# Retention scores: three split products as one contraction of 48 rows, laid out by DMAs through DRAM

## The edit

The high and low parts of q and k of each batch are written to DRAM (four DMAs) and read back (six DMAs) so that the 24 rows of one head hold high, low, high of q against high, high, low of k, two heads to a block of 48 rows, two such blocks on the partitions 0 and 64. The k blocks stand in `BIG`, which GpSimd sets to zero at the start, with the 128 columns of one stationary tile 8 elements apart. Each score block is then one matmul on 48 rows. The expansion of k on VectorE and ScalarE is gone. `QP`, the parts of q, moves to the two slots of `YN`.

```diff
 
 UNITS = [(0, TB), (TB, TB), (2 * TB, TB), (3 * TB, TB // 2), (3 * TB + TB // 2, TB // 2)]
 NU = len(UNITS)
+PAIR_ROWS = 64
+SPLIT_WRITES, SPLIT_READS = 4, 6
 OT_AT = {8: 0, 12: 1, 16: 2, 18: 3, 19: 4}
 XO_AT = {9: 0, 13: 1, 17: 2, 19: 3, 20: 4}
 X3_AT = {10: 0, 14: 1, 18: 2, 20: 3, 21: 4}
...
             eng.wait_ge(bank_full[place[key]], number[key])
 
 
+        qs, ks = [nc.dram_tensor(f"{n}_dram", [NB, P, 3, T], BF16, kind="Internal").ap()
+                  for n in ("qsplit", "ksplit")]
         rows = nc.dram_tensor("rows_dram", [N, D + 2 * NE], F32, kind="Internal").ap()
         ys = nc.dram_tensor("ys_dram", [TOPK * N, D], F32, kind="Internal").ap()
 
...
 
 
         H2P = HT[:].bitcast(BF16).rearrange("p (b w n) -> p b w n", b=NB, w=2)
-        QP = QT[:].bitcast(BF16).rearrange("p (w n) -> p w n", w=2)
-        KE = BIG[:].bitcast(BF16).rearrange(
-            "p (w c j s) -> p w c j s", w=2, j=HJ, s=CS)
+        QP = YN[:].rearrange("p s c -> p (s c)").bitcast(BF16).rearrange("p (s w n) -> p s w n", s=2, w=2)
+        QS = QT[:].bitcast(BF16).rearrange("p (b g n) -> p b g n", b=2, g=4)
+        KE = BIG[:].bitcast(BF16).rearrange("p (b g m c) -> p b g m c", b=NB, g=4, c=TC)
         KP = YG[:].rearrange("p s c -> p (s c)").bitcast(BF16).rearrange("p (s w n) -> p s w n", s=2, w=2)
         VP = Hb[:].rearrange("p t d -> p (t d)").bitcast(BF16).rearrange("p (w t d) -> p w t d", w=2, d=D)
         PP = PB[:].rearrange("p s c -> p (s c)").bitcast(BF16).rearrange("p (w s c) -> p w s c", w=2, c=512)
...
             return bass.AP(base.tensor, base.offset, [list(base.ap[0]), [chunk, SC // 2], [D + 2 * DH, NPAIR],
                                                       [1, DH]])
 
+        def stacked(a, hh=None):
+
+            at = PAIR_ROWS * a
+            return slice(at, at + 2 * 3 * DH) if hh is None else slice(at + 3 * DH * hh, at + 3 * DH * (hh + 1))
+
+        def by_chunk(ap):
+            return ap.rearrange("p (c s) -> p c s", s=CS)
+
+        def across_chunks(ap):
+
+            return ap.rearrange("p (s c) -> p c s", c=TC)
+
+        def by_pair(dram, b, a):
+
+            return dram[b].rearrange("(a g q) w n -> a (q w) g n", a=2, g=4)[a]
+
         def low_made(eng, n):
 
             eng.wait_ge(sem("plo_pool" if n % 2 else "plo_ready"), n // 2 + 1)
...
             for k in range(TOPK):
                 sp.dma_start(ys[N * k:N * k + N, :].rearrange("(p t) d -> p t d", p=P), X1[:]).then_inc(
                     sem(f"ys_zeroed{k}"), 16)
+
+            for b in range(NB):
+                sp.wait_ge(sem("q_ready"), b + 1)
+                sp.wait_ge(sem("qlo_ready"), b + 1)
+                sp.wait_ge(sem("k_ready"), b + 1)
+                sp.wait_ge(sem("klo_ready"), b + 1)
+                sp.dma_start(qs[b, :, 0:2, :], QP[:, b % 2, :, :]).then_inc(sem("splits_stored"), 16)
+                sp.dma_start(qs[b, :, 2, :], QP[:, b % 2, 0, :]).then_inc(sem("splits_stored"), 16)
+                sp.dma_start(ks[b, :, 0:3:2, :], KP[:, b % 2, :, :]).then_inc(sem("splits_stored"), 16)
+                sp.dma_start(ks[b, :, 1, :], KP[:, b % 2, 0, :]).then_inc(sem("splits_stored"), 16)
+                sp.wait_ge(sem("splits_stored"), 16 * SPLIT_WRITES * (b + 1))
+                if b == 0:
+                    sp.wait_ge(sem("ke_zero"), 1)
+                else:
+                    sp.wait_ge(sem("stacked"), 16 * SPLIT_READS * b)
+                if b >= 2:
+                    filled(sp, ("s", SB * (b - 1) - 1, HG - 1))
+                for a in range(2):
+                    sp.dma_start(QS[stacked(a), b % 2], by_pair(qs, b, a)).then_inc(sem("stacked"), 16)
+                    for hh in range(2):
+                        sp.dma_start(KE[stacked(a, hh), b, :, CS * hh:CS * (hh + 1), :].rearrange(
+                            "p g m c -> p g (m c)"), by_pair(ks, b, a)[3 * DH * hh:3 * DH * (hh + 1)]).then_inc(sem("stacked"), 16)
 
             sp.wait_ge(sem("av_done"), NB * TC)
             sp.dma_start(EW1, ew1).then_inc(sem("in_ew"), 16)
...
         def _(pool):
             nc.gpsimd.memset(VZ, 0.0).then_inc(sem("vz_zero"), 1)
             nc.gpsimd.memset(X1[:], 0.0).then_inc(sem("x1_zero"), 1)
+            nc.gpsimd.memset(BIG[:], 0.0).then_inc(sem("ke_zero"), 1)
             nc.gpsimd.memset(idx[:], FAR).then_inc(sem("idx_blank"), 1)
             pool.wait_ge(sem("vz_zero"), 1)
 
...
             PARTS = ((0, 0), (0, 1), (1, 0))
 
             def scores(u):
-                pe.wait_ge(sem("kexp_ready"), u // SB + 1)
-                pe.wait_ge(sem("kexp_act"), u // SB + 1)
-                pe.wait_ge(sem("qd_ready"), u // SB + 1)
+                b = u // SB
+                pe.wait_ge(sem("stacked"), 16 * SPLIT_READS * (b + 1))
                 for g in range(HG):
                     key = ("s", u, g)
                     room(pe, key)
-                    rows32 = slice(32 * g, 32 * g + 32)
                     for i in range(SC):
-                        at = slice(CS * (SC * u + i), CS * (SC * u + i + 1))
+                        c = SC * u + i
                         for r in range(2):
-                            for wk, wq in PARTS:
-                                last = nc.tensor.matmul(bank(key)[:, (2 * i + r) * CS:(2 * i + r + 1) * CS],
-                                                        KE[rows32, wk, SC * u + i, 2 * r:2 * r + 2, :].rearrange(
-                                                            "p j s -> p (j s)"),
-                                                        QP[rows32, wq, at], start=(wk == wq == 0), stop=(wk == 1))
+                            last = nc.tensor.matmul(bank(key)[:, (2 * i + r) * CS:(2 * i + r + 1) * CS],
+                                                    KE[stacked(g // 2), b, 2 * (g % 2) + r, :, c % TC],
+                                                    QS[stacked(g // 2), b % 2, 2 * (g % 2) + r,
+                                                       (c % TC) * CS:(c % TC + 1) * CS],
+                                                    start=True, stop=True)
                     done(key, last)
 
             def chunk_states(u):
...
                     pe.wait_ge(sem("yn_ready"), b - 1)
                 y = ybank[b % 2][:, (c % TC) * CS:(c % TC + 1) * CS]
                 if c % TC:
+                    pe.wait_ge(sem("qd_ready"), b + 1)
                     pe.wait_ge(sem("state_ready"), state_number(c - 1) + 1)
                     nc.tensor.matmul(y, SM[:, (c - 1) % 4, :], QD[:, c * CS:(c + 1) * CS], start=True, stop=False)
                 pe.wait_ge(sem("vz_ready"), 8 * (u + 1))
...
             rms_rstd(3)
             for b in range(NB):
                 filled(act, ("q", b))
-                nc.scalar.copy(QP[:, 0, toks(b)], bank(("q", b))[:]).then_inc(sem("q_ready"), 1)
+                if b >= 2:
+                    act.wait_ge(sem("splits_stored"), 16 * SPLIT_WRITES * (b - 1))
+                nc.scalar.copy(QP[:, b % 2, 0, :], bank(("q", b))[:]).then_inc(sem("q_ready"), 1)
                 filled(act, ("k", b))
-                if b >= 2:
-                    act.wait_ge(sem("kexp_ready"), b - 1)
-                    act.wait_ge(sem("kexp_act"), b - 1)
-                nc.scalar.copy(KP[:, b % 2, 0, :], bank(("k", b))[:]).then_inc(sem("k_ready"), 1)
+                nc.scalar.copy(across_chunks(KP[:, b % 2, 0, :]), by_chunk(bank(("k", b))[:])).then_inc(
+                    sem("k_ready"), 1)
                 if b + 2 < NB:
                     h_T(b + 2)
                 filled(act, ("v", b))
                 nc.scalar.copy(VP[:, 0, tiles(b), :], by_tile(bank(("v", b))[:])).then_inc(sem("vhi_ready"), 1)
                 nc.scalar.copy(V[:, tiles(b), :], by_tile(bank(("v", b))[:])).then_inc(sem("v_ready"), 1)
-
-                act.wait_ge(sem("k_ready"), b + 1)
-                act.wait_ge(sem("klo_ready"), b + 1)
-                for w in range(2):
-                    last = nc.scalar.activation(KE[:, w, TC * b:TC * b + TC, HJ - 1, :],
-                                                KP[:, b % 2, w, :].rearrange("p (c s) -> p c s", s=CS), ACT.Copy,
-                                                scale=const("quad", HJ - 1, 1))
-                last.then_inc(sem("kexp_act"), 1)
 
             def group_rstd(b):
                 act.wait_ge(sem("gn_var"), b + 1)
...
             for b in range(NB):
                 filled(dve, ("q", b))
                 dve.wait_ge(sem("q_ready"), b + 1)
-                tt(QP[:, 1, toks(b)], bank(("q", b))[:], QP[:, 0, toks(b)], ALU.subtract).then_inc(sem("qlo_ready"), 1)
+                if b >= 2:
+                    dve.wait_ge(sem("splits_stored"), 16 * SPLIT_WRITES * (b - 1))
+                tt(QP[:, b % 2, 1, :], bank(("q", b))[:], QP[:, b % 2, 0, :], ALU.subtract).then_inc(
+                    sem("qlo_ready"), 1)
+                filled(dve, ("k", b))
+                dve.wait_ge(sem("k_ready"), b + 1)
```

(15 more changed lines are left out.)

## The program it belongs to

```python
def _retnet_scan(q, k, v, gamma):
    def step(S, qkv_t):
        q_t, k_t, v_t = qkv_t
        S = gamma[None, :, None, None] * S + k_t[..., :, None] * v_t[..., None, :]
        o_t = jnp.einsum('bhd,bhde->bhe', q_t, S)
        return (S, o_t)
    ...
q = (h @ Wq.T).reshape(Bx, Tx, H, d)
k = (h @ Wk.T).reshape(Bx, Tx, H, d)
v = (h @ Wv.T).reshape(Bx, Tx, H, d)
y = _retnet_scan(q, k, v, jax.nn.sigmoid(gamma))
y = _group_norm(y, gn_w, gn_b).reshape(Bx, Tx, Dx)
```

## The kernel as it stood

| | us |
|---|---|
| median of 3 runs | 343.48 |
| lowest and highest run | 338.9, 343.68 |
| the profiled execution's own time | 338.93 |
| its span, first to last instruction | 337.0 |
| busy: TensorE matmul, weight load | 255.9, 195.6 |
| busy: VectorE, ScalarE, GpSimd | 232.3, 137.6, 143.3 |

### Its profile

One profiled execution on the slowest core, in us unless ns is written; L12 is line 12 of the kernel. 1 busy time (PEld: TensorE's weight loads), 2 busy tenths in 40 slices (PEclk: granted clock), 3 DMA queues, 4 the chain that ended last, 5 costly groups with the idle time before them and its releaser, 6 DMA issues.

```text
span 337.0 us, 7693 instructions
## 1 busy us (share of the span) xinstructions
PE 255.9 (76%) x2983; PEld 195.6 (58%) x2991; DVE 232.3 (69%) x672; ACT 137.6 (41%) x281; POOL 143.3 (43%) x185
## 2 busy tenths in 40 slices
PE   0689999999997889798999988867479999830000
PEld 0367988988996746583777885433356766510000
DVE  2699965889997687668778756677872743222793
ACT  2587456243423086554464543000014535320735
POOL 9145474488888720000002222000175677471940
PEclk9999569999797599999999996999659999985555
DMA  7900000000000560000001011100001000006104
GB/s 220 409 15 3 3 2 5 2 4 4 3 4 3 220 278 2 1 3 0 0 2 31 24 41 33 16 2 1 2 11 31 7 0 21 22 1 201 49 1 124
DMA packets 15396, 15.15 MB, mean 45 GB/s; under 512 B 3936, under 2 KB 14304, under 8 KB 14720
## 3 DMA queue, kind: packets, MB, share of 16 engines
q1 hardware_dynamic: 14080, 13.94, 12.4%
q0 software_dynamic: 1280, 0.71, 1.0%
HBM read 11.09 MB, written 5.64 MB: 50 GB/s over the span
## 4 chain that ended last, share of the span: by engine, by line
PE 34%; DVE 16%; ACT 3%; issue 2%; DMA 2%; POOL 1%; ACTq 0%; SPq 0%; POOLq 0%; DVEq 0%
PE ring L995 5%; PE ring L987 4%; PE ring L676 3%; PE ring L892 3%; DVE stats L1467 3%; PE ring L878 2%; PE ring L929 2%; PE ybank L987 2%; PE ring L941 1%; PE ybank L892 1%; DVE P L1643 1%; DVE mv L1470 1%; DVE KD L1777 1%; DMA Hb<-ys_dram 1%; ACT HT L1253 1%
## 5 line engine op out<-in xcount | busy, mean ns | idle before, releaser
L631 POOL DMA_INDIRECT VZB<-rows_dram,idx x20 | 21.2, 1062 | 44.3 <-DVE idx L1699 40.0
L760 PE MATMUL ybank<-PB,VZB 128*128 128x64 bf16 x768 | 33.4, 206 | 3.2 <-POOL PB L573 2.7
L760 PEld LDWEIGHTS ybank<-PB,VZB 128*128 128x128 bf16 x768 | 32.4, 109 | 4.4 <-POOL PB L573 3.1
L1153 ACT CAST PB<-P 128x512 bf16<-128x512 f32 x32 | 19.4, 618 | 28.1 <-DVE P L1420 27.1
L611 POOL TENSOR_TENSOR GT<-QD,mv 128x512 f32<-128x512 f32 x3 | 3.1, 1043 | 62.7 <-DVE mv L1470 62.7
L727 PE MATMUL ring<-QT,BIG 32*128 32x64 bf16 x768 | 24.2, 196 | 0.7 <-DVE QD L1325 0.5
L640 POOL DMA_INDIRECT ys_dram<-PB,SM x20 | 20.3, 1017 | 10.0 <-issue 4.6
L727 PEld LDWEIGHTS ring<-QT,BIG 32*128 32x128 bf16 x768 | 23.1, 98 | 2.3 <-issue 1.2
L1420 DVE TENSOR_TENSOR P<-ring,M 128x512 f32<-128x512 f32 x32 | 20.5, 681 | 5.5 <-PE ring L727 5.4
L573 POOL TENSOR_TENSOR PB<-P,PB 128x512 bf16<-128x512 f32 x16 | 20.0, 1248 | 9.4 <-ACT PB L1153 8.6
L1233 ACT ACTIVATE M<-ring,VC 128x320 f32<-128x320 f32 x11 | 5.8, 527 | 42.6 <-PE ring L987 42.5
(11 more groups left out here) (281 smaller groups left out, 676.9 us busy)
## 6 DMA issues: line engine op xcount, KB each, us to landing
BIG<-ew_dram SPq DMA_DIRECT2D x2, 2048.0 KB, 10.0
ys_dram<-X SPq DMA_DIRECT2D x2, 1024.0 KB, 7.5
W<-w_dram SPq DMA_DIRECT2D x1, 1124.0 KB, 8.5
X<-x_dram SPq DMA_DIRECT2D x4, 256.0 KB, 5.8
KD<-ys_dram SPq DMA_DIRECT2D x4, 256.0 KB, 4.4
Hb<-ys_dram SPq DMA_DIRECT2D x4, 256.0 KB, 5.4
out_dram<-HT SPq DMA_DIRECT2D x4, 256.0 KB, 2.3
rows_dram<-GT SPq DMA_DIRECT2D x3, 256.0 KB, 2.4
```

The source lines that it names most:

```text
L631: nc.gpsimd.indirect_dma_start(out=XE[:, pair_slot(r, k), :], out_offset=None, in_=rows, in_offset=bass.IndirectOffsetOnAxis(ap=idx[:, r, ...
L760: last = nc.tensor.matmul(y, VS[:, u % 2, i, wv, r, :], PP[:, wp, HG * (u % 2) + g, at:at + CS], start=(c % TC == 0 and r == wv == wp == 0 ...
L1153: nc.scalar.copy(PP[:, 0, n % 8, :], P32[:, n % 3, :]).then_inc(sem("phi_ready"), 1)
```

## Timing with the edit

Change in run time: +4.0%.

The kernel takes 352.89 us after the change (351.86 to 355.39, 4 runs) against 342.88 us before (338.9 to 343.68, 4 runs): ratio 1.0396, interval 1.0339 to 1.0452. It is slower: by 10 us from median to median, by some 13 us by the ratio, and by 13.0 us from span to span of the two profiled executions, 350.0 and 337.0 us. Some executions of a kernel come out slower as a whole, and the ratios leave these out, so a ratio need not be the quotient of the two medians.

A forecast was written before the change was run, and what follows sets the result against it. VectorE was taken as the bound up to 37 us, TensorE by a small margin in the units; gains of 3 us in front, 2 in the later five units and 4 in the first three gave 343.5 - 9 = 334.5 us, range 327 to 344.

The forecast's parts named there:

- The memset of the k blocks: Start of the kernel: an added memset like the 6.9 us one fits where GpSimd idles for 14.9 us.
- The front: Before the first masked score: 8.3 us of k expansion leaves VectorE, of which only 3 us were counted as gain.
- The waits of batches 2 and 3 for the stores of batches 0 and 1: Before masking: split buffers may be overwritten only after these stores, so 3 of 8.3 us were counted.
- The units: Scan chunks after masking starts: 2 us gained in the later five, 4 in the first three, TensorE narrowly the bound.
- The removed matmuls: Score blocks: 512 of 768 matmuls go, two thirds of 24.2 us, some 16 us of TensorE or 2 a unit.
- the strongest way to the slower side: Score weight loads at a third speed, round trip 15 us not 9, clock falling: near 351 us; slower over 2%: 0.12.
- the retention's delay passes on to the end: Stages after the retention: they follow in line, so what the retention gains, 9 us, reaches the kernel's end.

## Afterwards

### Why the prediction was wrong

The forecast was 334.5 us, faster; measured were 352.89 us, slower than before by 10 us from median to median and 13 by the spans (ratio 1.0396, 1.0339 to 1.0452). In what follows a unit is four chunks of the scan, and the stage is the stretch from the first masked score to the group statistics of the last batch. The main cause: the change makes the first masked score 12.1 us late (48.4 us against 36.3), through a memset that holds VectorE up and through writes of k that scatter 2-byte values 16 bytes apart; and the cheaper scores give nothing back, as the stage lasts 75.8 us after and 75.7 before. With the memset moved behind VectorE's small operations the kernel took 347.62 us, and with k written in a row as well (the scores then belong to other tokens, with the same amount of work) 340.38 us, the time of the kernel before (ratio 1.000, 0.9951 to 1.0049).

- The memset of the k blocks was said to fit where GpSimd idles, at no cost. This step failed. GpSimd was idle, but VectorE was not free of it: an operation on 128x8 values that took 0.17 us before took 6.21 us, until the memset ended that had started 0.8 us ahead of it, and ScalarE and all projections waited behind it. Moving the memset alone brought the first masked score from 48.4 to 43.5 us and some 5 us of the time back. The Trainium skill, page "SBUF — State Buffer", section "Who interferes with whom", says that copies, casts and tensor_scalar operations can enter a mode that takes the port pair shared with GpSimd, and that whoever comes first holds it for its whole instruction. The trace agrees: the operation held up is a tensor_scalar, it came second, and it took 6.21 us. That it was this port pair is not shown by a run.
- The front was summed as a gain of 3 us: 8.3 us less of VectorE, less waits for the stores. The term left out is the writes of the two parts of k with a step of 8 elements. They take 2.45 us each, where the same operations writing in a row took 0.59 us (ScalarE) and 0.68 (VectorE, which also reads the high part with that step, so that only ScalarE's copy shows the write by itself); they follow one another in each of four batches. Writing k in a row moved the first masked score from 43.5 to 35.4 us and the time from 347.62 to 340.38. The Trainium skill, page "Advanced Engine Details and Errata", section "SBUF Cachelines", says that SBUF has lines of 16 bytes and that touching another line with each access is penalised; it gives no factor. The trace agrees in kind, with a factor of 3.6 to 4.2 here. The prediction saw the step of 8 elements, but only in the reading of the stationary tiles.
- The waits of batches 2 and 3 for the stores of batches 0 and 1 were foreseen and are there: with the memset late and k in a row, batch 3 waits 3.3 us for them, and the first masked score comes at 35.4 us, 0.9 us ahead of before, not 3.
- The units were to gain 6 us, 2 of them in the later five and 4 in the first three, because TensorE was the bound there by a small margin. The stage gained nothing. TensorE itself did gain: it was done with the last chunk 70.5 us after the first masked score, 75.7 before. But VectorE was still at older work and took the last group statistics 5.3 us after that chunk, where before it took them as soon as the chunk was done. Leaving two of the three products out of the old kernel, with no other change, took 14.5 us of score matmuls off TensorE and left the time at 340.77 us against 341.41 (ratio 0.9981, 0.9938 to 1.0023). Making VectorE's subtractions for the low part 7.5 us shorter instead (on 64 of 512 columns) left it at 339.29 against 340.13 (0.997, 0.9925 to 1.0015). Both together took 334.62 us (0.9889, 0.9799 to 0.998), with the stage 6.6 us shorter, where each alone had made it 0.5 and 1.4 shorter. The prediction read VectorE's idle time, 32 - 29.47 = 2.5 us, as room for TensorE's gain, and counted more in the first units since TensorE had no gaps there. It was not room: TensorE and VectorE are two bounds of nearly the same length, and relieving one leaves the other.
- The removed matmuls were priced at 16 us, two thirds of 24.2 us. The saving was 24.2 - 16.8 = 7.4 us, since the strided stationary tiles load more slowly: with the memset late, k in a row and the columns in a row too, the 256 matmuls took 10.3 us instead of 16.7. At the end of the kernel this was worth 2.1 us by the medians (340.38 to 338.24). The prediction named it as the strongest way to the slower side and put the end at 351 us, with a round trip through DRAM of 15 us. That this lies close to the 352.89 measured is luck: the loss came from the front, and with the loads and the round trip left as they were, the two edits there took the kernel to 340.38 us.
- That the retention's delay passes on to the end was right: 12.1 us at the first masked score, 12.2 at the last group statistics, 13.0 in the span.

What stays open: why TensorE and VectorE don't overlap better, when TensorE idles 14 of 75.2 us of the stage with one product and VectorE 20 of 74.3 us with the shorter subtractions. The order of the work on the two was not changed in any run. Two rivals were not tested. With one product TensorE's busy time in the stage fell by 10.8 us (71.78 to 60.95) and not by 14.5, at a mean granted clock of 0.82 rather than 0.86; no run held the clock. And VectorE spent 8.5 us of the stage after the change on nine operations on 128x1 values of the norms, against 4.4 before; the longest took 1.2 us beside an operation of GpSimd, where others of that size took 0.22, and no run moved GpSimd's work away from them.

### What to carry to other kernels

When a layout moves a transposition into an engine's write or a weight load, price the write by its step, and look at every engine that touches the layout, not at one. An idle engine is no free place for a long memset: ask which operations of its neighbour meet it there. And where two engines are each busy for most of a stage (95% and 81% here) and hand work to each other, don't take the gap between them as the gain of relieving one: leave work out of one of them, then of both, before building the costly version.

### What the runs showed of the hardware that was not expected

- A bf16 write of 128x512 with a step of 16 bytes took 2.45 us on ScalarE and on VectorE alike, against 0.59 and 0.68 us in a row (VectorE also read one input with that step).
- A stationary tile of 48x128 bf16 with its columns 16 bytes apart was loaded in 137 to 167 ns (least and median) against 92 to 95 ns in a row, and 256 matmuls took 16.7 against 10.3 us of TensorE.
- A VectorE operation on 128x8 float32 values stood for 6.21 us beside a GpSimd memset of 6.93 us. Another memset of that size, at the start of the program, did not lengthen the tensor_tensor and tensor_reduce beside it (0.69 us each).
